# Moving the tiles that TensorE streams to other byte offsets than the tiles of their weights

## The edit

The tiles are declared in another order with small fillers between them, so that the streamed tile and the weights' tile of each stage no longer start at the same place modulo 512 bytes. By the sizes, wqk and wv start at 128 modulo 512, y and v at 256, w0 at 320, adj_h and adj_l at 448, and x, t, x1t and wgt stay at 0. The rows of v_h and v_l become 1,536 bytes long, of which the same 258 columns are used. The distances are 64 for t, 128 and 384 for y and V, 256 for scores, 192 for the first layer's output and 256 for attention, counted from one tile to the other in one direction or the other. No instruction is added or removed.

```diff
--- before.py
+++ after.py
@@ -13,6 +13,7 @@
 BANK = 512
 EPS = 1e-5
 COPIES = 64
+VROW = 384
 RING = 3
 
 
@@ -30,10 +31,9 @@
 
 
 
+
         adj = sbuf("adj", [P, RING, BLOCKS, NODES])
         xin = sbuf("xin", [P, 2, BLOCKS, FEATURES])
-        adj_h = sbuf("adj_h", [P, BLOCKS, NODES], f32r)
-        adj_l = sbuf("adj_l", [P, BLOCKS, NODES], f32r)
         x_h = sbuf("x_h", [P, BLOCKS, FEATURES], f32r)
         x_l = sbuf("x_l", [P, BLOCKS, FEATURES], f32r)
         t_h = sbuf("t_h", [P, CHUNKS, NODES], f32r)
@@ -43,27 +43,33 @@
         x1b = sbuf("x1b", [P, BLOCKS, FEATURES])
         x1t_h = sbuf("x1t_h", [P, CHUNKS, NODES], f32r)
         x1t_l = sbuf("x1t_l", [P, CHUNKS, NODES], f32r)
-        y_h = sbuf("y_h", [P, CHUNKS, NODES], f32r)
-        y_l = sbuf("y_l", [P, CHUNKS, NODES], f32r)
         wgt = sbuf("wgt", [P, BLOCKS, NODES])
         wgt_h = sbuf("wgt_h", [P, BLOCKS, NODES], f32r)
         wgt_l = sbuf("wgt_l", [P, BLOCKS, NODES], f32r)
         u = sbuf("u", [P, BLOCKS, FEATURES])
         yout = sbuf("yout", [P, 2, BLOCKS, FEATURES])
         x_abs = sbuf("x_abs", [P, BLOCKS, FEATURES])
-        wv_h = sbuf("wv_h", [P, CHUNKS, BANK], f32r)
-        wv_l = sbuf("wv_l", [P, CHUNKS, BANK], f32r)
-        w0_h = sbuf("w0_h", [P, CHUNKS, FEATURES], f32r)
-        w0_l = sbuf("w0_l", [P, CHUNKS, FEATURES], f32r)
-        wqk_h = sbuf("wqk_h", [P, CHUNKS, FEATURES], f32r)
-        wqk_l = sbuf("wqk_l", [P, CHUNKS, FEATURES], f32r)
         w0_f = sbuf("w0_f", [P, CHUNKS, FEATURES])
         wk_f = sbuf("wk_f", [P, CHUNKS, FEATURES])
         warm = sbuf("warm", [P, HALF], f32r)
+        by_128 = sbuf("by_128", [P, 32])
+        wqk_h = sbuf("wqk_h", [P, CHUNKS, FEATURES], f32r)
+        wqk_l = sbuf("wqk_l", [P, CHUNKS, FEATURES], f32r)
+        wv_h = sbuf("wv_h", [P, CHUNKS, BANK], f32r)
+        wv_l = sbuf("wv_l", [P, CHUNKS, BANK], f32r)
+        by_256 = sbuf("by_256", [P, 32])
+        y_h = sbuf("y_h", [P, CHUNKS, NODES], f32r)
+        y_l = sbuf("y_l", [P, CHUNKS, NODES], f32r)
+        v_h = sbuf("v_h", [P, BLOCKS, VROW], f32r)
+        v_l = sbuf("v_l", [P, BLOCKS, VROW], f32r)
+        by_320 = sbuf("by_320", [P, 16])
+        w0_h = sbuf("w0_h", [P, CHUNKS, FEATURES], f32r)
+        w0_l = sbuf("w0_l", [P, CHUNKS, FEATURES], f32r)
+        by_448 = sbuf("by_448", [P, 32])
+        adj_h = sbuf("adj_h", [P, BLOCKS, NODES], f32r)
+        adj_l = sbuf("adj_l", [P, BLOCKS, NODES], f32r)
+
         ident = sbuf("ident", [P, P])
-
-        v_h = sbuf("v_h", [P, BLOCKS, VCOLS], f32r)
-        v_l = sbuf("v_l", [P, BLOCKS, VCOLS], f32r)
         c_key = sbuf("c_key", [P, BLOCKS])
         x_sum = sbuf("x_sum", [P, BLOCKS])
         neg_half = sbuf("neg_half", [P, BLOCKS])
@@ -367,7 +373,8 @@
                         reach(pe, wgtl_out, m, 4, k + 1)
                     for q in queries:
                         for n, (st, mv) in enumerate(passes(wgt_h, wgt_l, v_h, v_l)):
-                            last = nc.tensor.matmul(psum[:, Q_BANK[q], 0:VCOLS], st[:, k, q * P:(q + 1) * P], mv[:, k, :],
+                            last = nc.tensor.matmul(psum[:, Q_BANK[q], 0:VCOLS], st[:, k, q * P:(q + 1) * P],
+                                                    mv[:, k, 0:VCOLS],
                                                     start=(k == 0 and n == 0), stop=(k == BLOCKS - 1 and n == 2))
                         if k == BLOCKS - 1:
                             last.then_inc(q_mm, 1)
```

## The computation

```python
def _L0_gnn_ref(x, a, kernel):
    t = jnp.einsum('bnm,bmf->bnf', a, x)
    out = jax.nn.relu(jnp.einsum('bnf,fd->bnd', t, kernel))
    mask = (jnp.sum((x != 0).astype(jnp.float32), axis=-1, keepdims=True) > 0).astype(jnp.float32)
    return out * mask

def _L1_gnn_ref(x, adj, Wq_w, Wq_b, Wk_w, Wk_b, Wv_w, Wv_b):
    query = jnp.einsum('bnd,od->bno', x, Wq_w) + Wq_b
    keyt = jnp.einsum('bnd,od->bno', x, Wk_w) + Wk_b
    value = jnp.einsum('bnd,od->bno', x, Wv_w) + Wv_b
    weight = adj * jnp.exp(jnp.einsum('bqd,bkd->bqk', query, keyt))
    weight = weight / jnp.sum(weight, axis=2, keepdims=True)
    return jnp.einsum('bqk,bkd->bqd', weight, value)

x = _layernorm(x + _L0_gnn_ref(x, adj, L0_gnn_kernel), axis=-1)
x = _layernorm(x + _L1_gnn_ref(x, adj, ...), axis=-1)
```

## The kernel as it stood

| | |
|---|---|
| median of 3 runs | 441.44 us (439.69 to 442.19) |
| the profiled execution, its own time | 439.98 us |
| its span in the profile | 438.0 us |
| TensorE matmul busy | 427.0 us (97%), 2669 instructions |
| TensorE weight load busy | 385.3 us (88%), 2669 instructions |
| VectorE, ScalarE, GpSimd busy | 347.0, 280.5, 193.1 us |
| share of TensorE in the chain that ended last | 94% |
| mean granted TensorE clock | 0.997 |

### One profiled run, no edit

How to read it: one execution, slowest core, us unless ns; L and a number is a source line. 1 busy time by engine, 2 the same in 40 slices (tenths; PEclk the granted TensorE clock), 3 DMA queues, 4 the chain that set the end, 5 groups by cost and what they waited for, 6 DMA issues and landing times.

```text
span 438.0 us, 7499 instructions
## 1 busy us (share of the span) xinstructions
PE 427.0 (97%) x2669; PEld 385.3 (88%) x2669; DVE 347.0 (79%) x919; ACT 280.5 (64%) x565; POOL 193.1 (44%) x159
## 2 busy tenths in 40 slices
PE   7999999999999999999999999999999999999893
PEld 7889899898988989899898989989898898989793
DVE  3778698796969879697896969879696987968785
ACT  5584675767757586675758657576775758656262
POOL 4163454625436363444626435462543636321211
PEclk9999999999999999999999999999999999999998
DMA  7713105023050411406032050602305051100102
GB/s 244 271 50 104 42 1 190 4 71 122 2 192 1 147 47 50 143 0 194 1 97 96 12 182 1 189 5 65 130 0 193 1 138 56 48 1 1 50 0 96
DMA packets 15732, 35.47 MB, mean 81 GB/s; under 512 B 1744, under 2 KB 3024, under 8 KB 15696
## 3 DMA queue, kind: packets, MB, share of 16 engines
q1 hardware_dynamic: 15120, 34.48, 24.0%
q10 hardware_dynamic: 576, 0.52, 0.4%
HBM read 26.61 MB, written 8.39 MB: 80 GB/s over the span
## 4 chain that ended last, share of the span: by engine, by line
PE 94%; DVE 2%; DMA 1%; issue 1%; ACT 1%; DVEq 0%; POOLq 0%; POOL 0%
PE psum L310 20%; PE psum L303 20%; PE psum L370 20%; PE psum L289 10%; PE psum L354 10%; PE psum L261 6%; PE psum L381 3%; PE psum L265 3%; DMA adj<-in_adj_t 1%; DVE u L596 1%; PE psum L242 0%; DVE r L693 0%; DVE x1t_l L743 0%; PE psum L388 0%; DVE stats L699 0%
## 5 line engine op out<-in xcount | busy, mean ns | idle before, releaser
L772 POOL TENSOR_TENSOR adj_l<-adj,adj_h 128x512 fp32r<-128x512 f32 x56 | 72.1, 1299 | 117.5 <-ACT adj_h L464 117.5
L370 PE MATMUL psum<-v_h,wgt_h 128*128 128x258 f32 x256 | 72.4, 283 | 0.0
L370 PE MATMUL psum<-v_l,wgt_h 128*128 128x258 f32 x256 | 72.3, 282 | 0.0
L370 PE MATMUL psum<-v_h,wgt_l 128*128 128x258 f32 x256 | 72.2, 282 | 0.0
L543 ACT ACTIVATE wgt<-psum,c_key 128x512 f32<-128x512 f32 x64 | 43.7, 683 | 24.2 <-PE psum L303 24.2
L583 DVE TENSOR_TENSOR t_l<-psum,t_h 128x512 fp32r<-128x512 f32 x32 | 22.0, 691 | 46.8 <-ACT t_h L468 46.8
L802 POOL TENSOR_TENSOR x1b<-x,bv 128x1024 f32<-128x1024 f32 x16 | 38.2, 2387 | 45.0 <-DVE u L596 43.8
L310 PE MATMUL psum<-adj_h,x_h 128*128 128x512 f32 x128 | 51.2, 400 | 0.1
L537 ACT ACTIVATE wgt_h<-wgt 128x512 fp32r<-128x512 f32 x64 | 40.2, 628 | 16.2 <-DVE wgt L684 16.2
L310 PE MATMUL psum<-adj_h,x_l 128*128 128x512 f32 x128 | 50.0, 391 | 0.0
L303 PE MATMUL psum<-x1t_l,y_h 128*128 128x512 f32 x128 | 50.0, 391 | 0.0
(11 more groups left out here) (89 smaller groups left out, 1133.7 us busy)
## 6 DMA issues: line engine op xcount, KB each, us to landing
adj<-in_adj_t SPq DMA_DIRECT2D x64, 256.0 KB, 5.6
xin<-in_x SPq DMA_DIRECT2D x15, 512.0 KB, 6.4
out<-yout SPq DMA_DIRECT2D x15, 512.0 KB, 3.0
xin<-in_x ACTq DMA_DIRECT2D x4, 128.0 KB, 5.8
wq_f<-in_wq_bq SPq DMA_DIRECT2D x1, 258.0 KB, 5.3
w_f<-in_w SPq DMA_DIRECT2D x1, 256.0 KB, 3.8
wk_f<-in_wk SPq DMA_DIRECT2D x1, 256.0 KB, 4.2
wv_f<-in_wv_t SPq DMA_DIRECT2D x1, 256.0 KB, 5.8
```

The lines of the kernel that those rows point to most:

```text
L370: last = nc.tensor.matmul(psum[:, Q_BANK[q], 0:VCOLS], st[:, k, q * P:(q + 1) * P], mv[:, k, :], start=(k == 0 and n == 0), stop=(k == BLO ...
L772: nc.gpsimd.tensor_tensor(adj_l[:, k, :], adj[:, m % RING, k, :], as32(adj_h[:, k, :]), ALU.subtract).then_inc(adjl_out, 1)
```

## Measured

The edit cost 0.75% of the run time.

The changed kernel took 443.48 us (median of six, 443.35 to 443.79) against 440.66 us for the kernel before (median of six, 439.69 to 442.19). The two medians stand at 1.0064; the comparison on record gives a ratio of 1.0075 with a 95% interval of 1.0059 to 1.0091, and either way the kernel became slower, by some seven tenths of a per cent. The profiled execution has a span of 441.6 us at a mean granted clock of 0.994.

A forecast was written before the change was run, and what follows sets the result against it. The prediction took TensorE to bound the kernel; intervals 0, vector and scalar work 0, no new wait and attention's 0.3 us gain gave 441.4 - 0.3, about 441. It forecast 441.0 us, range 431 to 447.

The forecast's parts named there:

- TensorE bounds the kernel, and no new wait comes: Whole run: TensorE busy all 26.00 us of a stretch; VectorE has 4.7 us of slack per graph, so no new wait.
- The 12 to 15 ns that a matmul takes beyond its columns: All 2,669 matmuls: time beyond the columns at 2.4 GHz, an estimated 35 us, read as a fixed cost of changing weights.
- the term for the intervals: Change in time from one matmul to the next, all stages: forecast as 0.
- Attention's slightly irregular 120.0 against 119.6 ns: Attention product, with V's rows 0 to 56 bytes off: 768 matmuls x 0.4 ns, a forecast gain of 0.3 us.
- The other distances may bring clashes that distance 0 avoids: All matmuls: distances of 64 to 384 bytes cost 3 ns each, giving 449 us; chance of slower 0.24.
- The alternative held to be the stronger: All matmuls: distance 0 makes the two reads clash, half the surcharge goes, about 424 us; chance of faster 0.30.

## Review

### Why the prediction was wrong

**Main cause.** The kernel became slower mainly because two products that stream 512 columns, t (the adjacency matrix times the features) and y (the first layer's result times the folded query and key weights), were put at distances of 448 and 384 bytes. A distance is the start of the streamed tile minus the start of the weights' tile, modulo 512 bytes; in the kernel before it was 0. The two account for 0.185 of the 0.255 us that a turn grew by. With these two moved alone in the kernel before, everything else as it was, the kernel took 443.23 us, 1.0079 times its time (1.0067 to 1.0092), as much as the whole change lost (1.0075). In that run's trace a t matmul follows the one before after 233.6 ns instead of 228.4, and one of y after 232.3 instead of 226.7 ns (means of the chain's pieces from 60 to 370 us). That the interval follows the distance and not the place was shown by moving the partner tile instead: with adj back at 0 and x at 64 modulo 512, 12 matmuls of t still took 2.80 us.

**TensorE bounds the kernel, and no new wait comes.** Right. TensorE is busy all 26.00 us of a stretch in both kernels, at the full granted clock, with the same longest wait of 1.4 us. The loss is all in the interval of matmuls.

**The 12 to 15 ns that a matmul takes beyond its columns are a fixed cost of changing weights, so the term for the intervals is 0.** This is the step that failed. The surcharge had been read as fixed because it was about the same at 512 and 258 columns, and in attention, where V's rows lay 0 to 56 bytes off. But all but one stage of the kernel before are at the very same distance, 0, and the exception reaches only 56 bytes: the rows could not show what happens at 64 to 448. They held no evidence for a fixed cost, since the suspected cause did not vary in them. With all stages at 448 the scores rose from 227.9 to 233.8 ns a matmul; with all at 320 attention fell to 118.7, from 120.8 with rows of the same length at distance 0. What the change moved in a turn, on average, was t +0.12, y +0.06, V +0.06, attention +0.04, scores +0.02 and output -0.04 us.

**Attention's slightly irregular 120.0 against 119.6 ns is worth 0.3 us of gain.** The sign was wrong. With V's rows lengthened alone, so that all of them lie at distance 0, attention rose from 120.0 to 120.8 ns a matmul and the kernel took 440.94 us, 1.0028 times its time (1.0017 to 1.0039), about 1.2 us more. The 0.4 ns by which attention differs from V were not the price of irregular rows. Attention's rise in the changed kernel comes with these rows and not with its distance of 256: it is 120.8 ns at 256 as well as at 0.

**The other distances may bring clashes that distance 0 avoids, at 3 ns a matmul 449 us.** The right direction stood only as the second of two alternatives, and as an equal price for all. The mean over a turn's 164 matmuls is 0.255 us / 164 = 1.6 ns, made of about +5 ns in t and y, +2.3 ns in V, 1 ns or less in scores and attention and a gain in the first layer's output. The alternative held to be the stronger, that leaving distance 0 gives half of the surcharge back (424 us), has no support: the best of the layouts tried, all stages at 320, took 0.9999 times the time of before (0.9984 to 1.0014), since the narrow products' gain is eaten by the wide ones' loss.

**Two reads that should not disturb each other.** The Trainium skill, "TensorE: Matmul & The Clock Gate", section "Back-to-back issue gap", gives N / 2.4 + 2.5 ns for an isolated matmul of N columns on the warm array, about 216 ns for 512, and about 131 ns for 512 in a stream of weight loads and matmuls. The traces here, with new weights for each matmul, show 227 to 234 ns, above both figures, and neither formula nor figure has the layout in it. The Trainium skill, "SBUF — State Buffer", section "Who interferes with whom", counts two independent read ports for TensorE, one for the streamed operand and one for the weights, and lets it wait for nobody. With identical instructions the interval of t moved from 228.4 to 233.6 ns when only the relative addresses of these two operands changed. Two reads that are independent throughout do not account for that; where they would meet, the runs do not show.

**What stays open.** That the read of the next weights and the stream clash somewhere in SBUF is what the dependence on both tiles' addresses suggests; both begin at the same time in the timeline. No run took the weight loads away, so the mechanism was not shown. The period is not settled either: at a distance of 256 scores took 228.3 to 228.7 ns and attention 120.6 to 120.8, all but what they take at 0, so a period of 256 bytes fits these runs as well as one of 512. V at a distance of 128 took 121.9 ns a matmul in the changed kernel and 120.0 ns with the same distance at other addresses. With t and y moved alone, V and scores rose by 0.8 and 0.6 ns on average at an unchanged distance of 0. And with V's longer rows alone the half of t behind attention rose from 2.73 to 2.75 us, which has no explanation here.

### What to carry to other kernels

When matmuls run back to back, the placement in SBUF of the streamed tile relative to its weights' tile is a parameter of the kernel worth about one per cent here (1.0121 with all stages at 448, 0.9999 with all at 320). For streams of 512 float32r columns these runs favour starting both at the same place modulo 512 bytes. Read the effect from the chain's time for a counted run of matmuls, stage by stage, because gains and losses cancel in the total. Equal values in rows where the suspected cause never varied are no evidence that it has no effect. Padding rows to a round size can cost: here V's rows of 1,536 bytes instead of 1,032 lost a quarter of a per cent.

### What the hardware showed that was not expected

Mean time from one matmul to the next (ns), from the chain's pieces between 60 and 370 us of all eight traces, by distance modulo 512:

| distance | 512 columns | 258 columns | 256 columns |
|---|---|---|---|
| 0 | y 226.7, scores 227.9 to 228.5, t 228.4 to 229.3 | V 119.6 to 120.4, attention 120.8 | 119.6 |
| 0 to 56, by row | | attention 120.0 | |
| 128 | | V 121.9 and 120.0 | |
| 256 | scores 228.3 and 228.7 | attention 120.6 and 120.8 | |
| 320 | 229.6 to 229.8 | V 119.2, attention 118.7 | 117.9 |
| 384 | y 231.7 to 232.5 | | |
| 448 | t 232.8 to 233.6, y 233.6, scores 233.8 | V 120.0, attention 120.8 | 117.9 |

At 512 columns the interval rises with the distance from 256 on; from 0 to 448 it is 4 to 7 ns, or 2 to 3%. Distances between 0 and 256 were not tried at this width. At 256 columns both distances tried were 1.7 ns better than 0. The transposes kept 108.8 to 109.0 ns in all eight traces.

The start of the kernel differs between executions, whatever the layout. In the profiled execution with V's rows lengthened alone, the first eight matmuls of t, of 512 columns, started 0.41 to 0.43 us apart, until 10.57 us, and then 0.23 us apart, with the granted clock shown as 1.00 throughout; the first 24 took 6.81 us where the kernel before took 5.71. The same stands in the profiled executions with the partner tiles moved (6.80 us) and with all stages at 448 (6.37 us). That execution took 442.0 us, at the upper end of 440.33 to 442.08, so a slow start probably explains why many of the kernels have some executions 1 to 2 us above the rest. It is up to half of the effect looked for here, and the reason to go by the turns in the middle of the run.
